# The layer norm of the residual stream in layers 1 to 5 on ScalarE instead of VectorE, with GpSimd forming its bias

## The diff under test

For items of layers 1 to 5 GpSimd, after `arstd`, forms `amr = mean * arstd` and then negates it, each step waiting for the one before. ScalarE computes `xn = x * arstd + amr` by two activations, between its piece of the expert weights and the query's `nqmax`. VectorE's two operations at L1307 go away; for the items of layer 0 it keeps its own. The semaphore `s_xna` takes the place of `s_xn` in GpSimd's waits.

```diff
--- before.py
+++ after.py
@@ -161,6 +161,7 @@
         eratio = sb("eratio", [P, TB], f32, att)
         erstd = [sb(f"erstd{i}", [P, 2 * TB], f32, att) for i in range(2)]
         arstd = [sb(f"arstd{i}", [P, TB], f32, att) for i in range(2)]
+        amr = [sb(f"amr{i}", [P, TB], f32, att) for i in range(2)]
         hf = h0b[:, 0, TB:2 * TB, :]
         hT = [sb(f"hT{i}", [P, 2, TB, KH, P], f16, att) for i in range(2)]
         EQhl = sb("EQhl", [P, 2, KH, SEQ], f16, att)
@@ -182,6 +183,7 @@
         s_wq, s_wk, s_wv, s_wo = sem("s_wq"), sem("s_wk"), sem("s_wv"), sem("s_wo")
         s_astat, s_amv, s_avar, s_arstd, s_xn = (sem(n) for n in ("s_astat", "s_amv", "s_avar", "s_arstd", "s_xn"))
         s_hg, s_hf, s_h, s_xb = (sem(n) for n in ("s_hg", "s_hf", "s_h", "s_xb"))
+        s_amr, s_xna = sem("s_amr"), sem("s_xna")
         s_hh, s_quot = sem("s_hh"), sem("s_quot")
         s_hT = [sem(f"s_hT{i}") for i in range(2)]
         s_eqT = [sem(f"s_eqT{i}") for i in range(2)]
@@ -619,6 +621,7 @@
                 pool.sem_inc(s_passed, 1)
                 pool.tensor_tensor(Wn[:, 1, lo], Wsc[:, :], Wn[:, 0, lo], ALU.subtract).then_inc(s_wnlo, 1)
 
+            pool.sem_inc(s_amr, 2 * NB + 4)
             gather_item(0)
 
             def one(t, p, kind, c):
@@ -646,7 +649,7 @@
                         low_half(u, 1 - p)
                 elif have(u):
                     pool.wait_ge(s_rows, 48 * (layer(u) + 1))
-                    pool.wait_ge(s_xn, u + 1)
+                    pool.wait_ge(s_xna, u + 1)
                     pool.sem_inc(s_passed, 1)
                     pool.tensor_tensor(xn[:, :, :], xn[:, :, :], row(0), ALU.mult).then_inc(s_hg, 1)
                     pool.tensor_tensor(tiles(u), tiles(u), row(2), ALU.add).then_inc(s_xb, 1)
@@ -676,8 +679,14 @@
                     low_half(u, 1 - p)
                 if have(w) and not early(w):
                     pool.wait_ge(s_avar, w + 1)
-                    wait(pool, s_xn, w - 1)
+                    wait(pool, s_xna, w - 1)
                     pool.tensor_tensor(arstd[p][:, :], avar[:, :], mhalf[:, 0:TB], ALU.pow).then_inc(s_arstd, 1)
+                    pool.wait_ge(s_arstd, w + 1)
+                    pool.sem_inc(s_passed, 1)
+                    pool.tensor_tensor(amr[p][:, :], amv[p][:, :, 0], arstd[p][:, :], ALU.mult).then_inc(s_amr, 1)
+                    pool.wait_ge(s_amr, w * 2 + 5)
+                    pool.sem_inc(s_passed, 1)
+                    pool.tensor_scalar(amr[p][:, :], amr[p][:, :], -1.0, None, ALU.mult).then_inc(s_amr, 1)
                 if kind == CUT:
                     cut(cut_at(t, pool))
 
@@ -1128,6 +1137,16 @@
                     act.wait_ge(s_xlo, c + 1)
                     act.sem_inc(s_passed, 1)
                     expert_high(c, staged_last(c) if kind == LAST else staged(c))
+                w = t + 5
+                if have(w) and not early(w):
+                    act.wait_ge(s_amr, w * 2 + 6)
+                    act.sem_inc(s_passed, 1)
+                    act.wait_ge(s_hf, w)
+                    act.sem_inc(s_passed, 1)
+                    for k in range(TB):
+                        last = A(xn[:, k, :], X[:, bass.ds(seq(w) * TB + k, 1), :].rearrange("p a n -> p (a n)"), ACT.Identity,
+                                 bias=amr[1 - p][:, k:k + 1], scale=arstd[1 - p][:, k:k + 1])
+                    last.then_inc(s_xna, 1)
                 if have(u):
                     act.wait_ge(s_qmax, u + 1)
                     A(nqmax[:, :], qmax[:, :], ACT.Copy, scale=-1.0 / WS).then_inc(s_nqmax, 1)
@@ -1161,6 +1180,7 @@
                     n_ = cut_at(t, act)
                     cut(n_, layer(t) + 1, n_ - WSL if isinstance(t, int) else t % WSL)
 
+            act.sem_inc(s_xna, NB)
             item_loop(act, one, 5, between={ITEMS - 4: lambda: high(0), ITEMS - 2: lambda: high(1)})
 
 
@@ -1291,9 +1311,9 @@
                     V.bn_aggr(mv[:, GT * g + t, :], stats[:, half + t:half + t + 1, :]).then_inc(s_stat, 1)
 
             def norm(w, p):
-                dve.wait_ge(s_arstd, w + 1)
-                wait(dve, s_hf, w)
                 if early(w):
+                    dve.wait_ge(s_arstd, w + 1)
+                    wait(dve, s_hf, w)
                     for k in range(TB):
                         last = V.scalar_tensor_tensor(eratio[:, k:k + 1], evar[p][:, k:k + 1], erstd[p][:, k:k + 1],
                                                       erstd[p][:, TB + k:TB + k + 1], ALU.mult, ALU.mult)
@@ -1302,11 +1322,6 @@
                         last = V.tensor_scalar(xn[:, k, :], G[:, w * TB + k, :], amv[p][:, k, 0:1], erstd[p][:, k:k + 1],
                                                ALU.subtract, ALU.mult)
                     last.then_inc(s_xn, 1)
-                    return
-                for k in range(TB):
-                    last = V.tensor_scalar(xn[:, k, :], X[:, bass.ds(seq(w) * TB + k, 1), :].rearrange("p a n -> p (a n)"),
-                                           amv[p][:, k, 0:1], arstd[p][:, k:k + 1], ALU.subtract, ALU.mult)
-                last.then_inc(s_xn, 1)
 
             def first_x(w, p):
 
@@ -1387,6 +1402,7 @@
                     if have(w) and not early(w):
                         dve.wait_ge(s_astat, (w + 1) * TB)
                         wait(dve, s_avar, w - 1)
+                        dve.wait_ge(s_amr, w * 2 + 1)
                     V.tensor_tensor(EQhl[:, 1, :, :], EQ[:, :, :], EQhl[:, 0, :, :], ALU.subtract).then_inc(s_eqlo, 1)
                 if early(t + 7) and have(u):
                     first_mean(t + 7, 1 - p)
```

## What the kernel has to compute

```python
def _layernorm(x, gamma, beta):
    mu = jnp.mean(x, axis=-1, keepdims=True)
    var = jnp.mean(jnp.square(x - mu), axis=-1, keepdims=True)
    return (x - mu) * jax.lax.rsqrt(var + LN_EPS) * gamma + beta
for l in range(depth):                       # depth 6, dim 256
    residual = x
    h = _layernorm(x, gamma[l], beta[l])
    q, k, v = jnp.split(h @ w_qkv[l], 3, axis=-1)
    q = jax.nn.softmax(q, axis=1)
    k = jax.nn.softmax(k, axis=2)
    context = jnp.einsum('bic,bjc->bij', k, v)
    out = jnp.einsum('bic,bij->bjc', q, context)
    x = out @ w_out[l] + b_out[l] + residual
```

## The kernel as it stood

| | before |
|---|---|
| median of three runs | 1415.7 us (1415.27 to 1416.71) |
| profiled execution, its own time / span | 1416.24 / 1414.5 us |
| busy: TensorE, VectorE, ScalarE, GpSimd | 89%, 73%, 59%, 68% |
| 300 to 880 us (items of layers 1 to 5): TensorE busy | 567.5 of 580 us |
| same stretch: VectorE / ScalarE / GpSimd busy | 534.3 / 466.1 / 509.9 us |

### Profiler output for the unedited kernel

One profiled execution on the slowest core, in us unless ns is written; L12 is line 12 of the kernel. 1 busy time (PEld: TensorE's weight loads), 2 busy tenths in 40 slices (PEclk: granted clock), 3 DMA queues, 4 the chain that ended last, 5 costly groups with the idle time before them and its releaser, 6 DMA issues. The chain is left out here.

```text
span 1414.5 us, 36926 instructions
## 1 busy us (share of the span) xinstructions
PE 1264.1 (89%) x10992; PEld 1056.4 (75%) x10993; DVE 1037.5 (73%) x2644; ACT 840.2 (59%) x2302; POOL 962.4 (68%) x970
## 2 busy tenths in 40 slices
PE   3315889999999999999999999879998999999996
PEld 3313777888888888888888888745565888888885
DVE  3236899899999999999888889767665545454543
ACT  2213677788788878878887777766542333333331
POOL 0767787888888988888898889647742243434343
PEclk8657999999999999999999999999999999999998
DMA  9953555745554564336333445744434444444441
GB/s 312 371 172 77 133 135 133 172 114 122 125 121 104 125 141 86 59 67 130 67 67 67 104 102 92 113 75 121 143 106 136 73 59 69 63 69 62 67 62 13
DMA packets 354629, 156.67 MB, mean 111 GB/s; under 512 B 284811, under 2 KB 338778, under 8 KB 354561
## 3 DMA queue, kind: packets, MB, share of 16 engines
q1 hardware_dynamic: 319234, 116.94, 36.7%
q0 software_dynamic: 21600, 25.34, 10.1%
q10 hardware_dynamic: 13728, 13.63, 2.7%
HBM read 48.70 MB, written 43.16 MB: 65 GB/s over the span
## 5 line engine op out<-in xcount | busy, mean ns | idle before, releaser
L797 PE MATMUL bank<-hT,Wc 128*128 128x256 f16 x2304 | 286.2, 275 | 45.3 <-DMA hT<-hhl 31.6
L797 PEld LDWEIGHTS bank<-hT,Wc 128*128 128x128 f16 x2304 | 226.8, 98 | 73.4 <-issue 45.8
L757 POOL DMA_INDIRECT out_rows<-h0b,payin x78 | 121.4, 1557 | 210.0 <-DVE h0b L1566 182.5
L894 PE MATMUL bank<-xTg,Wall 128*128 128x256 f16 x1872 | 211.0, 273 | 0.0
L894 PEld LDWEIGHTS bank<-xTg,Wall 128*128 x1872 | 182.9, 98 | 21.9 <-issue 0.2
L1171 ACT ACTIVATE silu<-bank 128x512 f32<-128x512 f32 x110 | 65.5, 596 | 177.4 <-PE bank L894 150.4
L1494 DVE SCALAR_TENSOR_TENSOR gT<-bank,silu 128x512 f32<-128x512 f32 x110 | 75.9, 690 | 112.4 <-ACT silu L1171 112.1
L651 POOL TENSOR_TENSOR h0b<-h0b,rows 128x512 f32<-128x512 f32 x80 | 101.6, 1270 | 79.3 <-DVE h0b L1307 39.7
L797 PE MATMUL bank<-Wc,MT 128*128 128x256 f16 x1152 | 142.4, 274 | 12.4 <-DVE MT L1348 12.4
L797 PE MATMUL bank<-khl,eqT 128*128 128x256 f16 x1152 | 141.3, 272 | 5.6 <-DVE khl L1360 0.3
L797 PE MATMUL bank<-Wc,hT 128*128 128x256 f16 x1152 | 143.1, 275 | 0.0
(11 more groups left out here) (163 smaller groups left out, 2673.1 us busy)
## 6 DMA issues: line engine op xcount, KB each, us to landing
Wall<-in_L_tok_W SPq DMA_DIRECT2D x25, 512.0 KB, 8.4
Wall<-in_L_ffn_ew SPq DMA_DIRECT2D x24, 512.0 KB, 4.0
emb_last<-Wall ACTq DMA_DIRECT2D x20, 512.0 KB, 9.2
Wc<-Wn SPq DMA_DIRECT2D x40, 128.0 KB, 2.2
Wst<-in_L_attn_w_qkv SPq DMA_DIRECT2D x12, 384.0 KB, 3.6
h_rows<-Wall SPq DMA_DIRECT2D x8, 512.0 KB, 3.1
X<-h_rows POOLq DMA_DIRECT2D x8, 512.0 KB, 6.7
out_rows<-X SPq DMA_DIRECT2D x8, 512.0 KB, 3.3
```

Source lines behind the costliest of these rows:

```text
L757: pool.indirect_dma_start(out=out_rows, out_offset=bass.IndirectOffsetOnAxis(ap=got(j % PAYS, w, 0, i32), axis=0), in_=yout[j % 2][:, w, : ...
L797: last = mm(to, lhs(a, k, o), moving, start=(i == 0 and k == 0), stop=(i == 2 and k == 1))
L894: last = mm(to, cols(a, e, 2 * k + w, (2 * half + c) * P, P), moving, start=(n_ == 0), stop=(n_ == 5))
```

## On the chip

The kernel now needs 7.0% more time.

The changed kernel takes 1514.96 us (median of 8 runs) where the kernel before takes 1416.18 us (8 runs): ratio 1.0697, 95% interval 1.0686 to 1.0709, so 98.8 us or 7% slower. The forecast was 1459 us with a range up to 1478: the direction was right, the size less than half.

What follows compares the result with a forecast made beforehand. The prediction took the GpSimd-norm loop as the bound: 6.87 + 0.64 + 0.04 + 1.05 + 0.2 = 8.8 us against 8.2, times 80 items 48 us, taken as 43. It gave 1459 us, range 1437 to 1478.

Steps and rivals of the forecast that it cites:

- The ring: Layers 1 to 5: arstd, norm, GpSimd's scale and shift, next arstd; 8.28 us, becoming about 8.8 us with the change.
- ScalarE's own list: ScalarE gets 1.05 us more between khl and nqmax; in items converting an expert chunk, close to the same 8.8 us.
- relieving VectorE: VectorE loses the 1.08 us norm; gain at most TensorE's wait for VectorE's PR, 0.34 us of an item.
- GpSimd's part of the ring: From the start of GpSimd's L651 to the end of arstd: 6.87 us, kept unchanged in the new loop.
- The size of the bias and of the hand-offs: After arstd: multiply and negation 0.64 us, as in the later stage; 0.04 us before the norm, 0.2 us after.
- VectorE's norm: In one item before the change: begins 0.04 us after arstd, takes 1.08 us; on ScalarE about 1.05 us.
- the discount: VectorE was sometimes late before the norm, so some of the 0.6 us may be hidden: 43 instead of 48 us.
- ScalarE in front of its exponentials: ScalarE, working in order, stands before its exponentials until the bias arrives, so TensorE takes the loop's period, about 8.8 us.
- The way to the other side: GpSimd gets ahead within an item, bias always there; VectorE's relief removes 0.3 us wait: about 1392 us; chance faster 0.08.

## Review

### Why the prediction had the direction and not the size

**The main cause.** The period of an item in layers 1 to 5 is the length of a ring: GpSimd's large operations, arstd, then the normaliser, then GpSimd again, which may not overwrite the single `xn` and cannot use it before it is written. The change put two small operations and two dependent waits on GpSimd into that ring (0.79 us), and made the norm itself (0.87 to 1.09 us on average) and the gap before it (0.21 to 0.33) longer; the first multiply became 0.09 us slower. The mean period rose from 8.23 to 9.46 us; 1.23 us in 80 items are 98 us of the 98.8 measured. Taken apart on the chip: the bias alone, formed but with the norm still on VectorE behind it, cost 64.6 us (0.79 us in 80 items are 63). The norm on ScalarE without the bias cost 54.4 us, and 35.5 us once a collision of GpSimd with VectorE, which that variant had more of, was mostly moved out of the way. 64.6 and 35.5 are 100. The second number may not be the ring's alone, as ScalarE's own list was nearly as long as the ring in that variant.

**The ring: right.** The prediction said that the work does not leave the ring and that relieving VectorE, at best 0.3 us an item, would not count. GpSimd's part of the ring was foreseen at 6.87 us and measured at 6.86 in one item and 6.96 on average, the norm on ScalarE was foreseen at 1.05 and measured at 1.09. The Trainium skill, "ScalarE: Activation LUTs", section "What ACT_TABLE_LOAD costs", gives for an activation with a per-row bias about 280 ns and 0.833 ns per element, and 93 ns for another per-row operand; for 256 elements with bias and scale that makes an estimate of 586 ns, and the trace has 593.

**The size of the bias and of the hand-offs: wrong.** This is the step that failed. The prediction took 0.64 us for the bias from a stage whose waits are on constants with nothing between wait and operation; here each operation has a counter increment behind its wait, the gaps are 0.18 and 0.20 us instead of 0.09, and the bias costs 0.79. It took 0.04 us from GpSimd to the norm, the gap with which VectorE had begun, and ScalarE needed 0.34. It put 0.2 us from the norm to GpSimd's next multiply, where the row of the kernel before had 0.29 and the new trace has 0.30. These three are 0.15 + 0.30 + 0.10 = 0.55 us, 44 us in 80 items, of the 56 us that the forecast was short. With three of the increments taken out of the program and two waits exchanged, the gap to ScalarE fell from 0.34 to 0.19 us, the one before the multiply from 0.18 to 0.08, and the time by 10 us: the hand-off is partly the program's and really part of the ring.

**VectorE's norm, and the discount: wrong.** The prediction took one item for the kernel before: norm 0.04 us after arstd, 1.08 us long, 8.28 in all. On ScalarE the norm then looked like an even exchange, 1.05 for 1.08 us. That item's norm ran beside a weight that GpSimd cut; on average VectorE's norm took 0.87 us, so the exchange cost 0.22 us an item, 18 us in 80. The gap before it was 0.21 us on average, since it was about 0.3 us or more in every second item. Neither entered the forecast's subtraction, because that used the mean period of 8.2 us, in which the shorter norm and the longer gap are both contained. For the same reason the further 5 us, taken off because VectorE had sometimes been the late one, counted that lateness twice. And GpSimd's first multiply, taken as unchanged, became slower, 1.36 against 1.27 us on average, which in 80 items is 7 us. With the 44 us of the three terms, the 5 and the 7 make up the 56.

**ScalarE in front of its exponentials: seen, but not a cause of its own.** The prediction had ScalarE stand there until the bias arrives, and it did: 71.5 us in 70 waits, and TensorE waited 98.8 us for what ScalarE does next. But with the norm moved behind ScalarE's last work of the item the kernel took 1536.6 us, not less. These waits pass the ring's period on; taking them away gives nothing back. The remark that ScalarE's own list would be nearly as long as the ring was near the truth: in a variant without the bias, at a period of 8.69 us, ScalarE hardly waited for arstd any more in the items with an expert piece (4.1 us in all between 300 and 700 us).

**The way to the other side: not seen.** GpSimd cannot get ahead within an item, since its next arstd comes after operations that need the present norm. When one large operation of GpSimd was left out (1.22 us shorter), the kernel took 1480.1 us: 35 us less, with ScalarE unchanged. It did not give the full 98 us (80 times 1.22), because 0.40 us an item turned into a wait for the multiply just before it, 0.2 us into a wait for the statistics, and 0.16 us into collisions.

**What stays open.** In the kernel before, the norm began late in 38 of 71 items, in 28 of them straight behind VectorE's piece (VectorE is 94% busy from 300 to 700 us). What the ring, VectorE's list and TensorE (busy for 567.5 of 580 us) would each allow alone was not tried. Nor was a bias formed by one operation measured.

### What to carry to other kernels

Before moving an operation to an idle engine, follow the data both ways round: if the old engine's operation and the new one's lie between the same two operations of a third engine, the operation stays in the ring, and every small operation that the new form needs is added at full price, times the number of items. Take the old operation's length and the gap before it as means over many items, not from one: here 0.87 and 0.21 us against 1.08 and 0.04. Price each hand-off of such a ring with a row in which the same kind of program waits (register or constant, increments between, which engine), since here three mis-sized terms, most of them waits, made 44 us that the busy times do not show. In a ring put what does not depend on the late value ahead of it: the negated mean needs only the statistics, so it need not stand behind arstd (not tried here).

### What the runs showed of the hardware

VectorE's operation on an expert piece, which reads two operands from SBUF, and GpSimd's multiply of 128x512 hardly run beside each other: the second to start stretches by nearly the time that they would share. In the kernel without the bias VectorE was first by 0.02 us, and GpSimd's 1.27 us operation took 1.78; with the norm moved to the end of ScalarE's item GpSimd's addition of the same size was first by 0.03 us, and VectorE's 0.68 us took 1.78. From the first start to the last end it was 1.80 and 1.81 us, where the two one after the other would take 1.95. In the stretch with a piece in each item the multiply took 1.73 us on average, in the one with few 1.33, and moving VectorE's operation took 19 us off that kernel. The Trainium skill, "SBUF — State Buffer", section "Summary: rules for kernel authors", says that where VectorE has two SBUF inputs and the GpSimd operation reads SBUF, the second one to issue fully blocks until the first finishes. With the operations of this size the trace nearly agrees, in either order.

It does not hold for every GpSimd operation. In the kernel before, GpSimd's arstd (128x2, both inputs in SBUF) was running when VectorE's piece started, in 52 of 54 pieces, and neither became longer: arstd took 0.70 to 0.74 us and the piece 0.68. From the timeline of that kernel:

```profile
606.87 0.71 POOL L680 TENSOR_TENSOR arstd<-avar,mhalf 128x2 f32<-128x2 f32 x1
607.03 0.68 DVE L1240 SCALAR_TENSOR_TENSOR Wall<-Wall  x1
```

VectorE's norm (tensor_scalar, 128x256 in fp32) also met GpSimd's cut of a weight: started beside the cut, its first half took 0.76 us where it takes 0.41 alone. The cut itself took 1.00 us instead of 0.67 where it began 0.2 us behind VectorE's piece. With the norm on ScalarE (1.09 us on average) and the piece elsewhere in the item, the cut took 0.67 us in all 32 cases.

So a change of phase between two engines that exchange no data can move the time: here by about 20 us, up when the norm was moved and down when VectorE's piece was.
